# Expert blocks of a fused attention and mixture-of-experts kernel: the place of PE's register read of the expert number

**Profile.** The page is one execution under the profiler, slowest core; times in us unless marked ns, Lnnn a source line. Parts: engine busy times, 40 slices in busy tenths (PEclk is TensorE's granted clock), DMA queues, the critical chain, the costliest instruction groups (busy, mean ns, idle before and its releaser), DMA issues.

```text
span 419.4 us, 7633 instructions
## 1 busy us (share of the span) xinstructions
PE 319.4 (76%) x1995; PEld 143.3 (34%) x1995; DVE 314.0 (75%) x769; ACT 246.6 (59%) x506; POOL 207.0 (49%) x337
## 2 busy tenths in 40 slices
PE   4498669888898889888888889658689999996000
PEld 1232111112222223222232223346467777774000
DVE  3779773688898999989999872345878777776591
ACT  2454333677787877777777879724345555554041
POOL 5263000012456476785767748885802555555153
PEclk9979787999999999999999999967999999999555
DMA  7579893448484744756638252653211222211702
GB/s 173 106 200 173 237 279 77 107 110 207 104 201 87 173 93 86 198 98 157 124 79 212 59 172 63 179 164 90 75 52 52 77 78 76 78 60 38 206 28 73
DMA packets 119897, 51.37 MB, mean 122 GB/s; under 512 B 81936, under 2 KB 112912, under 8 KB 119856
## 3 DMA queue, kind: packets, MB, share of 16 engines
q1 hardware_dynamic: 116048, 45.88, 46.2%
q0 software_dynamic: 2272, 4.67, 3.3%
q10 hardware_dynamic: 1536, 0.34, 0.4%
HBM read 23.97 MB, written 26.76 MB: 121 GB/s over the span
## 4 chain that ended last, share of the span: by engine, by line
PE 40%; DVE 27%; issue 12%; DMA 8%; ACT 6%; POOL 4%; SPq 2%; POOLq 0%; ACTq 0%; DVEq 0%
DVE nmx L888 13%; PE pv_ps L1476 9%; PE pair L1515 4%; PE pair L1425 4%; PE pair L1381 4%; PE pair L1536 3%; PE pair L1517 3%; PE pair L1516 3%; DVE arena L910 2%; PE m_ps L1308 2%; PE pair L1524 2%; DVE hb L931 2%; ACT sl L1223 2%; DMA attD<-arena 2%; DMA arena<-biasF 1%
## 5 line engine op out<-in xcount | busy, mean ns | idle before, releaser
L888 DVE TENSOR_REDUCE nmx<-pair 128x2 f32<-128x1024 f32 x128 | 154.7, 1217 | 30.7 <-PE pair L1381 30.1
L1213 ACT ACTIVATE arena<-pair 128x1024 f32<-128x1024 f32 x86 | 86.3, 1018 | 33.2 <-PE pair L1425 32.1
L1425 PE MATMUL pair<-stQ,stK 50*128 50x512 bf16 x256 | 50.8, 395 | 16.7 <-DVE nmx L888 14.4
L1381 PE MATMUL pair<-stK,stQ 48*128 48x512 bf16 x256 | 52.0, 403 | 10.3 <-DMA stK<-stack 7.2
L700 POOL DMA_INDIRECT accD<-yb,goal x39 | 37.3, 957 | 45.2 <-DVE goal L985 42.9
L1213 ACT ACTIVATE E_late<-pair 128x1024 f32<-128x1024 f32 x42 | 42.2, 1019 | 11.8 <-PE pair L1425 11.2
L1223 ACT ACTIVATE sl<-pair 128x256 f32<-128x256 f32 x55 | 21.1, 384 | 42.8 <-PE pair L1517 41.8
L1476 PE MATMUL pv_ps<-arena,vap 128*16 128x512 f32 x344 | 46.1, 608 | 0.0
L931 DVE TENSOR_TENSOR hb<-sl,pair 128x256 f32<-128x256 f32 x55 | 23.1, 420 | 30.1 <-ACT sl L1223 28.2
L1381 PEld LDWEIGHTS pair<-stK,stQ 48*128 48x128 bf16 x256 | 12.6, 94 | 75.3 <-DVE nmx L888 32.3
L612 POOL DMA_INDIRECT xsD<-arena,dest x32 | 35.2, 1100 | 6.1 <-issue 6.1
(11 more groups left out here) (211 smaller groups left out, 641.9 us busy)
## 6 DMA issues: line engine op xcount, KB each, us to landing
xsD<-zero SPq DMA_DIRECT2D x8, 1032.0 KB, 7.6
arena<-biasF SPq DMA_DIRECT2D x16, 262.0 KB, 5.4
attD<-arena SPq DMA_DIRECT2D x16, 256.0 KB
arena<-in_wexp SPq DMA_DIRECT2D x9, 384.0 KB, 4.1
stQ<-stack SPq DMA_DIRECT2D x32, 96.0 KB, 3.3
stK<-stack SPq DMA_DIRECT2D x32, 96.0 KB, 3.4
xg<-xsD SPq DMA_DIRECT2D x39, 64.5 KB
stack<-parts SPq DMA_DIRECT2D x6, 384.0 KB, 3.3
```

Of the source, the lines that this page charges most:

```text
L888: ve.tensor_reduce(nmx[:, t % 2, jj, :, qt], pair[score_pair(k)][:], AX.X, ALU.max, negate=True).then_inc(s_s_max, 1)
L1213: ac.activation(E[n % 6], pair[scoreT_pair(k)][:], ACT.Exp).then_inc(s_e_done, 1)
L1381: mm = pe.matmul(bank[2 * score_pair(k) + half], columns(stQ[t % 4], half, jj, STACK)[:, P * qt:P * qt + P], columns(stK[t % 4], half, jj, ...
L1425: mm = pe.matmul(bank[2 * scoreT_pair(k) + half], columns(stK[t % 4], half, jj, KROWS)[:, P * kt:P * kt + P], columns(stQ[t % 4], half, jj ...
```

**Timings so far.**

| | before |
|---|---|
| time, median of 3 runs | 420.65 us (420.42 to 420.96) |
| profiled execution, time | 421.2 us |
| profiled execution, span | 419.4 us |
| mean granted TensorE clock | 0.922 |
| PE busy | 319.4 us (76%) |
| DVE busy | 314.0 us (75%) |
| ACT busy | 246.6 us (59%) |
| POOL busy | 207.0 us (49%) |

**Computes.**

```python
def _swiglu(x, wg, wu, wd):
    return jax.nn.silu(x @ wg) * (x @ wu) @ wd
...
tk_probs, tk_idx = jax.lax.top_k(probs, TOP_K)       # TOP_K = 2, probs over 8 experts
tk_probs = tk_probs / (jnp.sum(tk_probs, axis=-1, keepdims=True) + EPS)
w = jnp.sum(tk_probs[..., None] * onehot.astype(tk_probs.dtype), axis=1)
out = _swiglu(xf, sWg, sWu, sWd)                     # shared expert, 2048 x 128, hidden 256
for e in range(NUM_EXPERTS):
    out = out + w[:, e:e + 1] * _swiglu(xf, Wg[e], Wu[e], Wd[e])
```

**Patch.** The read of the expert number leaves gate_up and becomes a function of its own, called one step earlier: in step i, PE reads the number of the block of step i+1 after issuing gate_up(i) and ahead of hidden_back(i-1). The wait on the block map (s_map_done) goes with it.

```diff
+            def expert_of(b):
+                if b == 0:
+                    pe.wait_ge(s_map_done, 2)
+                first_of[b] = pe.value_load(e_int[b:b + 1, 0:1], min_val=0, max_val=NE)
+
             def gate_up(i):
...
                     pe.wait_ge(s_xbl, b + 1)
                     if b == 0:
-                        pe.wait_ge(s_map_done, 2)
                         pe.wait_ge(s_wl_done, len(EARLY))
                         pe.wait_ge(s_late_lo, len(LATE))
-                    e = pe.value_load(e_int[b:b + 1, 0:1], min_val=0, max_val=NE)
-                    first_of[b] = e
+                    e = first_of[b]
...
                 if i < NT + NB:
                     gate_up(i)
                 tail_slots(body, 2 * i)
+                if NT <= i + 1 < NT + NB:
+                    expert_of(i + 1 - NT)
                 if 1 <= i <= NT + NB:
                     hidden_back(i - 1)
```

**Effect.** The change made the kernel faster by 1.1%, by less than forecast and outside the stated range.

What follows compares the result with a forecast made beforehand. The prediction took a two-block loop through xbl and the register read to bound the block stage, PE afterwards. 38 blocks times (1.77 minus 1.52) gave 9.5 us, perhaps 0.4 more at the first block: 411.2 us, range 409.6 to 415.5.

Steps and rivals of the forecast that it cites:

- a loop sets the stage: Expert blocks: two-block loop of gate products to xbl 2.69 us plus read 0.81, 3.50 us, so 1.75 us a block.
- The read takes nearly all of the 0.81 us: Between xbl ready and gate products: the register read behind the wait on xbl makes up nearly all of 0.81 us.
- PE's array binds at 1.50 us a block: Expert blocks after the change: PE binds, 1.39 us for a tile plus 0.11 for the row transpose; loop 1.4 us.
- the read being hidden under the queued gate products: Read before transposes: sequencer reaches it about 0.2 us ahead of PE, and 0.70 us of queued gate products cover it.
- The forecast of 9.5 us for the 38 blocks: Block stage: 38 blocks times 1.77 minus 1.52 us, a little lost to marginal waits included, gives 9.5 us.
- The change only moves the read: Expert blocks: the read leaves the loop and stands between gate products and transposes; no size given for added records.
- The first block gains about 0.4 us: First expert block: its gate products lose part of their read too, perhaps 0.4 us.
- The stages behind the blocks only shift: After the expert blocks: later stages only shift in time, with no gain or loss of their own.
- The way to a slower kernel: Read waits for earlier matmuls or lacks cover: about 0.7 us a block, 2.2 us in all, near 437 us; slower 0.03.

**Why the prediction was wrong.**

- *Before the change, a loop sets the stage: xbl, the low half of a block's rows, then the read, then the gate products.* Right as far as it went. In the block at 334 us the read began 0.04 us after xbl ended and the gate products 0.77 us behind its start. But it was not the only loop, and on average only 0.10 us of a block was waiting for xbl: with the read merely moved ahead of the wait on xbl, at its old place, a block still took 1.748 us (1.766 before), because the wait on hTl (the low half of the transposed hidden values, which the down products need) then held PE's sequencer and the read behind it, and because the wait on xbl then cost 0.11 us as a record of its own. The change was worth more than that move since it put the read ahead of both waits.
- *The read takes nearly all of the 0.81 us from xbl to the gate products.* Right: the read is three records of PE's sequencer, 0.65 us from start to start, and another 0.1 us for the address arithmetic up to the gate products.
- **The step that failed: with the read out of the loop PE's array binds at 1.50 us a block, the read being hidden under the queued gate products.** I compared PE's array (1.50 us), DVE and POOL, and left out a resource of its own: the time in which PE's sequencer works through its instructions, one after the other. The read does not disappear when it leaves the loop; the same sequencer still spends 0.65 us on it in every block. With eight other waits and address computations at 0.11 to 0.17 us each its cycle is 1.65 us, and a block measured 1.647 us. So the sequencer was not the 0.2 us ahead of the array that would have let the queued gate products cover the read: from the fourth block on the read began 0.01 to 0.14 us after the first of them had started, and the weight load behind the read came about 0.25 us late. The forecast of 9.5 us for the 38 blocks became 4.5 us.
- The main cause of the measured outcome is therefore twofold. The gain came from taking the read out from behind two waits (1.766 to 1.647 us a block), and it stopped at the sequencer's own cycle. This was shown both ways, by kernels with the change and one thing more. One more instruction that waits for nothing, in each block, made the block 0.120 us longer (1.767 us, 420.81 us in all). Three redundant waits fewer, with the read left in place, made it 0.11 us shorter (1.535 us, 412.14 us). With one read for all blocks, which took the address arithmetic out of each block as well, it was 1.503 us (410.84 us), the value forecast for PE. These three times stand beside 422.48 us for the kernel before, taken with them.
- *The change only moves the read.* Not quite, and the forecast has no term for it. Before, the wait on xbl rode on the read itself, one record for both; with the read gone to where it needs no wait, a block has eleven sequencer records instead of ten, and the new one steps by 0.11 us.
- *The first block gains about 0.4 us.* It gained 0.86 us, from the first row transpose to the first gate products. There the whole read was exposed, and the first one is longer: its three records step by 0.55, 0.23 and 0.08 us. The wait on the block map had no part in it, as it was over 1.6 us ahead of the read. The 0.4 us are also missing from the sum: 420.65 less 9.5 is 411.2, and less both terms 410.8.
- *The stages behind the blocks only shift.* Right: from the last gate products to the end it was 38.7 and 38.6 us.
- *The way to a slower kernel, a read that waits until the matmuls ahead are done.* It did not happen: the read began while the block's later gate products had not started, and the read's own record took 0.31 us in the middle as before.
- The profiled execution also had 1.9 us more ahead of the stage, where half clock was granted for 47.8 us instead of 34.1; why it began late stays open. That hides part of the 5.4 us that the stage gained (4.5 by the 38 blocks, 0.86 at the first) in the spans; in the medians 4.2 us are seen, and 5.4 us lie inside the interval of the ratio (3.1 to 6.3 us).

**What to carry to other kernels.**

List the instruction stream of an engine as a resource beside the engine: for each iteration count the waits that stand as instructions of their own, the register reads and the address computations, multiply each by its distance from start to start (here 0.11 to 0.17 us, and 0.65 us for a bounded register read), and compare the sum with the array's time. A busy share of 100% on PE does not exclude that the sequencer starves it; rows with "issue" as releaser, repeated in each iteration, are the sign. Once it binds, dropping waits that an earlier wait in the same order implies gives time back until the array binds (here 0.11 us a block, 4.3 us in all), and a read of a register has to stand ahead of every wait that can hold the sequencer, not just ahead of the one that it stood behind.

**What the runs showed of the hardware that was not expected.**

- A wait on a semaphore that has long been reached costs PE's sequencer 0.11 to 0.13 us when it stands as an instruction of its own, and nothing that could be seen when it rides on another record: with two waits added to each block only one made a record, the one that then waited for two semaphores still stepped by 0.11 us, and the block grew by one step. The Trainium skill, Perfetto Trace Analysis, section "Identifying Dependency Chains", says that EventSemaphore instructions may be inserted ahead of an instruction that waits on several engines, to hold the further wait conditions. The records at the waits' lines agree.
- The sequencer can be well ahead of the array when its own cycle allows it: with the read merely moved ahead of the wait on xbl, the read at 339.11 us began when thirteen weight loads and matmuls issued ahead of it had not started. What it ran ahead of was only matmuls and weight loads; a wait in its path (hTl, 0.31 us instead of 0.11) stopped all that followed, whether or not that needed the data.
